# 32-bit background products at two to three per recurrence step, and GpSimd's background work between the tanh and the softmax's end

### Which function is being tuned?

```python
def step(carry, tgt):                       # 256 times, one after the other
    s, c, alpha = carry
    f = conv(alpha, conv_w)
    e = einsum('a,bta->bt', va, tanh(enc_proj + (s @ Wa_s.T)[:, None, :] + f @ Wa_f.T + ba))
    alpha_new = softmax(where(mask, e, -1e30), axis=1)
    g = einsum('bt,btd->bd', alpha_new, hbatch)
    y = tanh(g @ L_gy_w.T + L_gy_b + s @ L_sy.T) @ L_yy_w.T + L_yy_b
    rec = tgt @ L_ys.T + s @ L_ss.T + g @ L_gs_w.T + L_gs_b      # tgt = layernorm(x)
    ig, fg, cg, og = split(rec, 4, axis=1)
    c_next = sig(fg) * c + sig(ig) * tanh(cg)
    return (sig(og) * tanh(c_next), c_next, alpha_new), y

x = x + attention(layernorm(x), ctx);  x = x + ffn_int4(layernorm(x))
x = x + scan(step, targets=layernorm(x))
x = x + moe(layernorm(x))                   # router: softmax, top 2 of 16, then silu(x@g.T)*(x@u.T)@d
```

### Which lines change?

TensorE: the 32-bit background products get later and wider due times. The transposes stand three and one to a step, the gates' products four to a step, the outputs' first products three to a step, the 128-column output products three, and the router's eight units are released over four steps. The steps of VectorE, ScalarE and GpSimd are moved to suit, and the stages after the prelude begin 12 steps later (the experts at step 174, their down products at 212). GpSimd: its one background operation per step moves from behind the multiply by the reciprocal to the place before it, after a wait for VectorE's low part of the tanh (`th_lo_ready`), and the 128x512 subtraction for the experts' low input becomes two of 128x256 in two steps.

```diff
@@ -312,14 +312,14 @@
             return 1 + 4 * it
 
         DOWN0 = 61
-        SPLIT = 104
+        SPLIT = 106
         PRELUDE = 131
 
         def expert_step(it):
 
-            return 162 + 5 * it
-
-        DOWN1 = 200
+            return 174 + 5 * it
+
+        DOWN1 = 212
 
         def expert_bank(it, j):
 
@@ -508,24 +508,33 @@
             def background(now):
 
                 for b in range(B):
-                    while now[0] < DOWN0 + 8 * b + 10:
+                    while now[0] < DOWN0 + 8 * b + 11:
                         yield
                     rstd_of(5 * B + b)
                     yield
-                for b in range(B + 1):
-                    while now[0] < PRELUDE + 4 * b + 7:
-                        yield
+                for b in range(B + 2):
                     if b < B:
+                        while now[0] < PRELUDE + 4 * b + 12:
+                            yield
                         rstd_of(6 * B + b)
                         yield
-                    if b > 0:
-                        while now[0] < PRELUDE + 4 * b + 8:
+                    if b > 1:
+                        for kt0 in (0, 2):
+                            while now[0] < PRELUDE + 4 * b + 9 + kt0 // 2:
+                                yield
+                            input_half(b - 2, kt0)
                             yield
-                        input_low(0, b - 1)
-                        yield
                 pool.wait_ge(s["w1_in"], 48)
                 nc.gpsimd.tensor_copy(expert_half, expert).then_inc(s["expert_ready"], 1)
                 yield
+
+            def input_half(b, kt0):
+
+                cols, kts = slice(b * CL, (b + 1) * CL), slice(kt0, kt0 + 2)
+                pool.wait_ge(s["xT_ready"], 6 * B + b + 1)
+                last = nc.gpsimd.tensor_tensor(x1_part[0][1][:, kts, cols], xT[:, kts, cols], x1_part[0][0][:, kts, cols], ALU.subtract)
+                if kt0 > 0:
+                    last.then_inc(s["xl_ready"], 1)
 
             def input_low(c, b):
 
@@ -540,10 +549,11 @@
                 par = l % 2
                 pool.wait_ge(s["s_ready"], l + 1)
                 nc.gpsimd.tensor_copy(shist[:, l, :], s2[:, par, :]).then_inc(s["kept"], 1)
+                pool.wait_ge(s["th_lo_ready"], l + 1)
+                next(work, None)
                 pool.wait_ge(s["rinv_ready"], l + 1)
                 nc.gpsimd.tensor_tensor(ahist[:, l, :].rearrange("p (o b) -> p o b", o=2), ex[:, par, :].rearrange("p (o b) -> p o b", o=2),
                                         rinv[:, par:par + 1, :].broadcast_to([P, 2, B]), ALU.mult).then_inc(s["hist_done"], 1)
-                next(work, None)
 
             def prelude(c):
                 yield
@@ -838,7 +848,7 @@
                 nc.vector.bn_aggr(mv[:, q, :], stats[:, q, :]).then_inc(s["mv_ready"], 1)
                 yield
                 for half, cols in enumerate(halves):
-                    yield from due(t + 2, half)
+                    yield from due(t + 3, half)
                     dve.wait_ge(s["tr_done"], n - 1)
                     dve.wait_ge(s["rstd_ready"], n + 1)
                     last = nc.vector.tensor_scalar(xn[:, q, cols], x_sb[:, k, cols], mv[:, q, 0:1], rstd[:, q, 0:1], ALU.subtract, ALU.mult)
@@ -902,11 +912,11 @@
                     nc.vector.scalar_tensor_tensor(low, staged, WSCALE, high, ALU.mult, ALU.subtract).then_inc(s["split_done"], 1)
                     yield
                 for b in range(B):
-                    t = PRELUDE + 4 * b + 5
+                    t = PRELUDE + 4 * b + 9
                     yield from residual(b, bank[3 + b], s["yy_done"], b + 1, 1.0, t)
                     yield from norm(6 * B + b, b, t + 1)
-                yield from routing(PRELUDE + 25)
-                yield from due(PRELUDE + 30, 1)
+                yield from routing(PRELUDE + 35)
+                yield from due(PRELUDE + 42, 1)
                 dve.wait_ge(s["wT_ready"], 1)
                 nc.vector.tensor_tensor(wT[0][1], bank[4][0:NE, :], wT[0][0], ALU.subtract).then_inc(s["wT_low_ready"], 1)
                 yield
@@ -1164,7 +1174,7 @@
                     yield from tanh_tile(n, bank[3 + n % 2], s["gu_done"], n + 1, t + 4)
                     yield from high_tile(n, it, t + 6)
                 for b in range(B):
-                    k, t = B + b, DOWN0 + 8 * b + 13
+                    k, t = B + b, DOWN0 + 8 * b + 15
                     yield from due(t, 1)
                     act.wait_ge(s["tr_done"], 4 * B + k + 1)
                     act.wait_ge(s["rec_done"], k - 1)
@@ -1184,24 +1194,24 @@
                     act.wait_ge(w1_staged[p % 2], 16 * (p // 2 + 1))
                     nc.scalar.activation(high, staged, ACT.Copy, scale=WSCALE).then_inc(s["split_high"], 1)
                     yield
-                yield from due(PRELUDE + 2, 0)
+                yield from due(PRELUDE + 5, 0)
                 act.wait_ge(s["y_done"], 1)
                 act.wait_ge(s["fin_in"], 48)
                 nc.scalar.activation(uT[0:J, :, :], bank[3][0:J, :].rearrange("p (l b) -> p b l", b=B), ACT.Tanh, bias=bgy[:, 0:1]).then_inc(s["u_ready"], 1)
                 yield
                 for b in range(B):
                     for late, dst in enumerate((xT, x1_part[0][0])):
-                        yield from due(PRELUDE + 4 * b + 10, late)
+                        yield from due(PRELUDE + 4 * b + 16, late)
                         act.wait_ge(s["tr_done"], 6 * B + b + 1)
                         last = nc.scalar.activation(dst[:, :, b * CL:(b + 1) * CL], bank[3 + b][:].rearrange("p (k t) -> p k t", k=KT), ACT.Copy)
                         if late == 1:
                             last.then_inc(s["xT_ready"], 1)
                         yield
-                yield from due(PRELUDE + 25, 1)
+                yield from due(PRELUDE + 35, 1)
                 act.wait_ge(s["lgx_ready"], 1)
                 nc.scalar.activation(probs, lg, ACT.Exp).then_inc(s["pe_exp"], 1)
                 yield
-                yield from due(PRELUDE + 30, 0)
+                yield from due(PRELUDE + 42, 0)
                 act.wait_ge(s["wt_done"], 1)
                 nc.scalar.activation(wT[0][0], bank[4][0:NE, :], ACT.Copy).then_inc(s["wT_ready"], 1)
                 yield
@@ -1490,7 +1500,7 @@
             def turn(n, b, t):
 
                 for kt in range(KT):
-                    yield from due(t)
+                    yield from due(t + kt // 3)
                     if kt == 0:
                         pe.wait_ge(s["ln_ready"], n + 1)
                     last = nc.tensor.transpose(bank[3 + b][:, kt * P:(kt + 1) * P], xn[:, n % 2, kt * P:(kt + 1) * P], ident[:])
@@ -1501,10 +1511,10 @@
             def next_gates():
                 for b in range(B):
                     k = B + b
-                    yield from turn(4 * B + k, b, DOWN0 + 8 * b + 12)
+                    yield from turn(4 * B + k, b, DOWN0 + 8 * b + 13)
                     for gp in range(2):
                         for kt in range(KT):
-                            yield from due(DOWN0 + 8 * b + 14)
+                            yield from due(DOWN0 + 8 * b + 16 + (gp * KT + kt) // 4)
                             if gp == 0 and kt == 0:
                                 pe.wait_ge(s["xT_ready"], 4 * B + k + 1)
                             last = mm(bank[3 + b][:, gp * CL:(gp + 1) * CL], lys[:, kt, gp * P:(gp + 1) * P], xT_rec[k % 2][:, kt, :],
@@ -1526,7 +1536,7 @@
                 for part in range(4):
                     cols, rows = slice(P * part, P * part + P), slice(32 * part, 32 * part + 32)
                     for h in range(2):
-                        yield from due(PRELUDE)
+                        yield from due(PRELUDE + part)
                         if part + h == 0:
                             pe.wait_ge(s["hist_done"], CL)
                             pe.wait_ge(s["kept"], CL)
@@ -1538,7 +1548,7 @@
                     yield True
                 for b in range(B):
                     for part in range(4):
-                        yield from due(PRELUDE + 3)
+                        yield from due(PRELUDE + 6 + (4 * b + part) // 3)
                         if b + part == 0:
                             pe.wait_ge(s["u_ready"], 1)
                             pe.wait_ge(s["w1_in"], 48)
@@ -1547,10 +1557,10 @@
                             last.then_inc(s["yy_done"], 1)
                         yield True
                 for b in range(B):
-                    yield from turn(6 * B + b, b, PRELUDE + 4 * b + 9)
+                    yield from turn(6 * B + b, b, PRELUDE + 4 * b + 14)
                 for b in range(B):
                     for kt in range(KT):
-                        yield from due(PRELUDE + 23)
+                        yield from due(PRELUDE + 30 + b)
                         if b + kt == 0:
                             pe.wait_ge(s["xT_ready"], 7 * B)
```

(2 more changed lines are left out.)

### What does the profiler show before the change?

How to read it: one execution, slowest core, us unless ns; L and a number is a source line. 1 busy time by engine, 2 the same in 40 slices (tenths; PEclk the granted TensorE clock), 3 DMA queues, 4 the chain that set the end, 5 groups by cost and what they waited for, 6 DMA issues and landing times.

```text
span 1597.3 us, 41881 instructions
## 1 busy us (share of the span) xinstructions
PE 1482.6 (93%) x16879; PEld 868.7 (54%) x16879; DVE 944.2 (59%) x4417; ACT 536.7 (34%) x2043; POOL 248.4 (16%) x671
## 2 busy tenths in 40 slices
PE   5455999899999999999999999999999999999889
PEld 3342555455555555666655565655555555555443
DVE  4998455346666665655566656656666555555522
ACT  2352322133333333333344433333333333333311
POOL 3344233000111100101112101110001000000201
PEclk9657999999999999999999989989989999999979
DMA  8522000000000000000011100000000000000000
GB/s 322 190 93 55 1 1 0 1 1 2 2 3 2 2 14 2 2 2 2 2 48 56 33 2 2 2 2 2 2 2 2 8 22 2 2 2 2 2 1 27
DMA packets 18871, 36.78 MB, mean 23 GB/s; under 512 B 7796, under 2 KB 11043, under 8 KB 18676
## 3 DMA queue, kind: packets, MB, share of 16 engines
q1 hardware_dynamic: 18676, 34.10, 6.2%
HBM read 32.00 MB, written 2.10 MB: 21 GB/s over the span
## 4 chain that ended last, share of the span: by engine, by line
PE 85%; DVE 9%; issue 3%; ACT 1%; POOL 1%; SPq 1%; DMA 0%; POOLq 0%; DVEq 0%; ACTq 0%
PE bank L1617 16%; PE bank L1690 10%; PE bank L1633 8%; PE bank L1665 6%; PE bank L1348 6%; PE bank L1464 5%; PE bank L1479 4%; PE bank L1639 4%; PE bank L1363 3%; PE bank L1446 3%; PE bank L1581 3%; PE bank L1647 3%; PE bank L1674 2%; PE bank L1653 2%; PE bank L1440 2%
## 5 line engine op out<-in xcount | busy, mean ns | idle before, releaser
L1617 PE MATMUL bank<-krep,identb 128*128 128x512 f16 (+2 forms) x1170 | 333.5, 362 | 0.0
L1690 PEld LDWEIGHTS bank<-krep,uh 128*128 128x128 f32 x1020 | 139.8, 197 | 97.0 <-DVE krep L962 96.4
L1690 PE MATMUL bank<-krep,uh 128*128 128x128 f32 x1020 | 186.5, 307 | 4.4 <-DVE krep L962 4.3
L544 POOL TENSOR_TENSOR sscale<-ex,rinv 128x8 f32<-128x8 f32 x256 | 50.8, 199 | 658.6 <-DVE rinv L947 658.6
L1237 ACT ACTIVATE xs<-gat 64x8 f32<-64x8 f32 x255 | 52.9, 207 | 262.0 <-DVE gat L958 262.0
L1223 ACT ACTIVATE vbd<-bank 128x128 f16<-128x128 f32 x256 | 70.9, 277 | 204.1 <-PE bank L1633 204.1
L542 POOL COPY sscale<-s 64x4 f32<-64x4 f32 x256 | 65.6, 256 | 392.3 <-DVE s L977 392.3
L1228 ACT ACTIVATE eh<-bank,nmx 128x8 f16<-128x8 f32 x256 | 68.5, 267 | 171.4 <-PE bank L1656 171.4
L962 DVE TENSOR_TENSOR krep<-inv,ahn 128x128 f32<-128x128 f32 x510 | 123.9, 284 | 0.0
L1665 PEld LDWEIGHTS bank<-eh,krep 128*128 128x128 f16 x2048 | 68.9, 96 | 100.6 <-ACT eh L1228 99.2
L944 DVE TENSOR_TENSOR el<-ex,eh 128x8 f16<-128x8 f32 x256 | 42.8, 167 | 122.3 <-ACT ex L1229 122.1
(11 more groups left out here) (253 smaller groups left out, 3142.5 us busy)
## 6 DMA issues: line engine op xcount, KB each, us to landing
wbig<-d_gate_qT SPq DMA_DIRECT2D x4, 896.0 KB, 9.9
wbig<-d_up_qT SPq DMA_DIRECT2D x4, 896.0 KB, 20.8
wbig<-d_down_qT SPq DMA_DIRECT2D x1, 3584.0 KB, 30.5
d_out<-x_sb SPq DMA_DIRECT2D x8, 256.0 KB, 2.0
sscale<-d_gate_sT SPq DMA_DIRECT2D x2, 896.0 KB, 8.4
interT<-d_gate_sT SPq DMA_DIRECT2D x2, 896.0 KB, 14.9
sscale<-d_up_sT SPq DMA_DIRECT2D x2, 896.0 KB, 4.2
interT<-d_up_sT SPq DMA_DIRECT2D x2, 896.0 KB, 4.4
```

Of the source, the lines that this page charges most:

```text
L1617: mm(bank[7][:, 0:n], identb[:], hg2[:, 0].rearrange("p h g -> p (h g)")[:, 0:n], start=True, stop=True)
L1690: mm(bank[0][:, 0:P], uh[:, h, :], qv[:, h, :, :], start=False, stop=False, skip_group_check=True)
```

### How long did it take before?

| | |
|---|---|
| time, median of 3 | 1607.23 us (1607.16 to 1607.55) |
| profiled execution | 1599.05 us, span 1597.3 us |
| TensorE busy | 1482.6 us, 93% |
| VectorE, ScalarE, GpSimd busy | 944.2, 536.7, 248.4 us |
| chain that ended last | TensorE 85%, VectorE 9% |
| mean granted clock | 0.938 |
| reciprocals of the 256 steps (L947) | first at 330.2, last at 1500.4 us |

### What did the forecast say?

The step chain was taken as the limit: TensorE's products, fill, VectorE and ScalarE in turn. 1607.2 - 7 (clock) - 3.5 (GpSimd) - 1 (gates' stretch) = 1595.7 us, range 1588 to 1603.

### Did it help?

New time over old: 0.9951, so close to no change.

The kernel after takes 1603.62 us (median of 20 runs, 1597.17 to 1609.04), the kernel before beside it 1610.14 us (20 runs, 1605.03 to 1623.18). The ratio is 0.9951 with a 95% interval of 0.9932 to 0.9969. On the 1607.23 us of before that is 7.9 us less (5 to 11).

A forecast was written before the change was run, and what follows sets the result against it.

The forecast's parts named there:

- The clock, forecast at -7 us: Prelude, 931 to 1069 us: with two or three 32-bit products per step instead of six, most clock drops go, -7 us.
- What the drops cost: Prelude, 931 to 1069 us: 30 us at the lower clock, steps of 6.22 against 4.43 us, costing 8.7 us.
- The loss of 13.5 us in 931 to 1069 us: Prelude stretch before the change: 138 us hold 28.1 steps of 4.43 us undisturbed, so 13.5 us are lost.
- the forecast's two causes: Prelude, 931 to 1069 us: lower clock, 8.7 us, and GpSimd's four subtractions, 4.0 us, said to add up to the loss.
- GpSimd, forecast at -3.5 us: Four prelude steps: the 1.15 us subtraction beside VectorE's alpha spreading adds 0.99 us each; moving and halving it brings -3.5 us.
- The halves in the softmax's gap: Subtraction halves of some 0.6 us, placed where VectorE waits for the exponentials, should cost little.
- The gates' stretch: 655 to 793 us: 3.3 us are lost there, and wider spacing may return 1 us.
- The twelve more steps: The prelude grows by twelve steps, taken from steps that had only fill, so they add nothing.
- The way to a slower time: Clock drops stay or move; seventeen GpSimd operations beside the row maximum hold steps 0.6 us each: 1613 us; chance slower 0.06.
- The other half of that way: In the slower case, clock drops are not the 32-bit products' and stay, or move into the experts' steps.

### Why was the forecast right in direction and in which steps it failed?

The change made the kernel faster by 0.49% (ratio 0.9951, 0.9932 to 0.9969), 7.9 us of 1607; forecast were 1595.7 us, 11.5 us less. The main cause of the gain is GpSimd's operation, not the spacing of the 32-bit products. With the spacing kept and GpSimd's operation put back to its old place, the kernel took 1612.15 us, against 1604.53 for the whole change on the same chip: 7.6 us, the whole gain. With GpSimd's part alone it took 1601.86 us, no slower than the whole change. Steps are counted from 0 here, each from one GpSimd multiply by the reciprocal to the next; a drop is a stretch of them at a granted clock below 1.00.

**The clock, forecast at -7 us: this step failed.** It said that the drops come where six 32-bit products stand in a step, and that two or three, with fill between them, would let most drops go. The mean granted clock is 0.926 over 35 runs of before and 0.925 over 12 of after. With the spacing alone the kernel was not faster than before (ratio 1.0023, 0.9992 to 1.0054). In the kernel before, the sixteen products for the recurrence's outputs stood four, seven and five to a step. At three to a step they still bring a drop, and it spans more steps: steps 131 to 142 take 58.9 us before, 58.1 with GpSimd's part alone, and 63.4 and 66.8 us in two traces of after. That they bring it, at either density, was shown by replacing them one for one with 16-bit products of 512 columns: steps 138 to 142 went from 30.6 us at a granted clock of 0.61 to 22.6 us at 1.00, and the kernel to 1594.05 us. Type and width changed together, and which of them counts stays open. The error was to read "six to a step" as the cause because the drops stood beside it. In the trace before, the densest places and the 32-bit products were the same places, so it could not tell the two apart.

What the drops cost was put too low, at 8.7 us: steps 135 to 137 and 154 to 156 of the trace before take 37.5 us, and six undisturbed steps of 4.43 us take 26.6. The 10.9 us between them include what is left of a held addition in step 155. The loss of 13.5 us in 931 to 1069 us, with which the forecast's two causes agreed, was too low as well, since it came from a count of whole reciprocals: the 27 steps from 932.31 to 1067.20 us alone lost 134.9 - 27 x 4.43 = 15.3 us.

**GpSimd, forecast at -3.5 us: the mechanism held, and its size is known only roughly.** In the kernel before, its 1.15 us subtraction holds a VectorE addition of 0.17 us to 1.15 us, and TensorE waits 0.85 us for what follows; the step takes 5.42 us instead of 4.43. The operation held is the addition for the gates, just ahead of the spreading of the alphas that the forecast named. Three of the four steps show this price at the full clock, 2.9 us together; the fourth lies in a drop, where TensorE is idle for 0.23 us, and a cast of 0.92 us holds a fifth addition that the forecast did not count. With and without the new place the time differs by 7.6 us where the spacing is in; without the spacing it is 8.3 us by the medians and 3.2 by the ratio (0.9980, 0.9949 to 1.0010). What exceeds some 4 us lies in clock drops, which were longer in the trace with the held steps. Whether TensorE's waiting causes them was not shown: of five held steps at the full clock, three in the trace before and two with the spacing alone, four were followed by a step at 1.00 and one by a drop.

**The halves in the softmax's gap should cost little: this held.** Half a subtraction takes 0.67 us, and in the profiled execution seven of the eight steps with one take 4.42 to 4.51 us (the eighth, with the router's work as well, 4.94). Most of the gain is the place's, and the halving adds little: with the subtraction whole in the gap, three of the four steps took 4.99, 4.99 and 4.79 us, 1.3 us more in all, too little to stand out in the time (1605.23 us).

**The gates' stretch, forecast at -1 us: nothing came.** Steps 61 to 103 take 195.9 us before, and 196.7 and 195.1 us after. The drops are still there, in steps 81 and 89 before, once in steps 90 and 98 after, once in step 90 alone. The new due times did not space the gates' products at all: before they already stood four to a step (664.57 to 669.25 us and the step behind it, eight records each, two to a product), as they do after (675.81 to 680.48 us and the next), and at a granted clock of 1.00. So 32-bit products do not bring a drop everywhere.

**The twelve more steps cost nothing: this held.** Steps 212 to 254 take 192.4 us before and 192.7 and 192.8 after.

**The way to a slower time** was that GpSimd's operations hold the row maximum by 0.6 us each. They don't: in all 256 steps it takes 0.218 to 0.226 us. Most of GpSimd's seventeen begin only in its last 0.12 us; two cover it whole (the row maxima at 1068.92 and 1075.23 us), and it takes 0.225 us there too. The Trainium skill's page "SBUF — State Buffer" (section "Who interferes with whom") says that on this chip the row reduction never contends with GpSimd, and the trace agrees. The other half of that way, that the drops stay, came true.

On the forecast's 1607.23 us the measured ratio gives 1599.4 us, inside the range of 1588 to 1603. In part that is luck: the largest term, -7 for the clock, brought nothing, and GpSimd's operation was worth 7.6 us beside the spacing where 3.5 were put on it.

### What carries over to other kernels?

Look for a VectorE operation that lasts as long as the GpSimd operation beside it: its usual length (0.17 us) beside the long one (1.15 us) gives the price at once, and the remedy is a place where VectorE waits anyway, in pieces that fit it. A clock drop that stands beside dense work isn't shown to come from the density; replace that work, one for one, before rescheduling it, and check in the trace that the new due times have moved anything. A count of steps by busy time is good to a step only; measure from one instance to the next. Where executions differ by 1% through clock drops, one trace of each kernel can point the wrong way, as here (1599.05 before, 1608.91 after); compare single steps and take medians of many runs.

### What did the runs show of the hardware that was not expected?

TensorE's granted clock fell to its lower level (1.2 of 2.4 GHz) while the profile had the engine busy for 30.57 of 30.60 us, with 32-bit products of 128 columns in the steps; with 16-bit ones of 512 columns in the same places it stayed at 1.00 at 22.30 of 22.60 us. The Trainium skill's page "TensorE: Matmul & The Clock Gate" (section "The HAM clock gate") says that the gate goes by how busy the engine has been; here the profile's busy share doesn't tell one case from the other.

An extra 512-column fill behind each pair of the router's 32-bit products did not remove the drop there in its trace (30.5 us for the five steps 161 to 165, against 30.8 and 27.9 in two traces without it), while the kernel's mean clock rose from 0.925 to 0.933 and its median time fell by 3.6 us. The trace is that of the slowest of its twelve runs; these two are not reconciled.

On one chip the spread was narrower with the spacing: 34 of 35 runs of before go from 1597.96 to 1620.26 us (one took 1623.18), 12 with the spacing alone from 1608.05 to 1619.18, and 12 of after from 1598.95 to 1609.15. With GpSimd's part alone 12 runs go from 1595.99 to 1612.84. Fewer runs span less by themselves, and 18 runs of before on another chip go from 1599.17 to 1616.67, so this is a hint only.

VectorE's scalar operation on a 128x256 tile, 0.41 us alone, took 1.32 us beside a 1.15 us GpSimd subtraction that is listed 0.01 us later than it: of the two, the one listed first was the one held.
